# An MLP with its hidden units on partitions, its inner normalisation moved behind the down product

## The chip, the cores and the metric

The kernel runs on one core of a Trainium2 chip, as one program. The metric is the device time of one launch in microseconds (us), median of several runs. Five engines take part: TensorE (PE in the profile, its weight loads PEld), VectorE (DVE), ScalarE (ACT), GpSimd (POOL) and the DMA queues that SyncE (SP) issues. They wait for each other through semaphores only.

## The reference, cut to what matters

The program is four layers, each an attention and a feed-forward block with a residual, over x of 4 batches x 512 tokens x 128 features. Only the feed-forward block of layer 2 (an MLP) is changed. Its hidden layer has 512 units:

```
h  = layer_norm(layer_norm(x)) * ln1_g + ln1_b     # the outer block norm, then the MLP's own
u  = gelu(h @ w1 + b1)                              # 128 -> 512, w1 ternary-quantised
n  = (u - mean(u)) * rsqrt(var(u) + 1e-5) * ln2_g + ln2_b     # over the 512 units
x  = x + n @ w2 + b2                                # 512 -> 128, w2 ternary-quantised
```

Every one of the 2,048 tokens goes through it. In the inputs ln2_g, ln2_b, b1 and b2 are given as data and have to be applied.

## The kernel before, in words

The eight blocks run one after the other: a0, f0, a1, f1, a2, f2 (the MLP), a3, f3. Each block loops over the four batches, a batch being four tiles of 128 tokens. Each engine has its own hand-written order, and a block's first steps for the next block stand inside the end of the block before: `prep(stage, b, steps)` on DVE normalises X of batch b into `xn` in 17 numbered steps (0 and 1 statistics, 2 to 4 small arithmetic, 15 and 16 the normalised tiles; the POOL engine computes the root between, line 439). PE then transposes `xn` into bank `pb[6]` (line 928), and ACT copies it to `xnT`.

In the MLP before, tokens are on partitions after the up product. For each batch:

- DVE normalises twice (`prep2`, lines 2102 to 2110: 17 steps from X to `xn`, then the same from `xn` to `xn`), PE transposes four tiles, ACT makes `xnT` with scale and bias (line 842).
- PE, `up` (line 1330): for each tile a two-row product with the bias (1333) and a product 128 x 512 in f32 (1334) into `pb[0..3]`.
- ACT, gelu of each tile (849) into `big`; DVE, statistics over 512 units (1430, 1431), POOL the root, DVE `hidden_norm` (2124).
- PE, `turn` (1337): sixteen transposes a batch (1342) into `pb[4]`, `pb[5]`; ACT, `affine` (857): sixteen small activations with a scale and a bias each; PE, `down` (1346): a bias product (1348) and four products of 128 x 128 (1351) for each tile into `pb[7]`.
- DVE, `add` (2127): the result added to X (2130), which tells the next block.

Batches overlap by one: PE issues `up(b + 1)`, then `turn` and `down` of b, then the transposes of b + 2. `mlp_w` lies in `mw`, called `wq` once it is quantised. Between a2 and the loop POOL scales and splits the row `bd_row` for the last block (lines 515 to 521: a product, a cast and a subtraction over 1 x 1536). In the block a3, DVE's order holds softmaxes (1476, 1481), the divisions (1489, 1494), `prep` for the batch after next, and statistics for f3 (`send_ln`), whose roots POOL computes (`root_sent`).

Of the kernel before, what the change touches and what calls it, by code (L numbers as in the profile page):

```python
# [27 lines left out]
P = 128  # L28
# [99 lines left out]
def build(nc, x, ctx, attw, cols, rows, biases, router, moe_w, mlp_w, bdown, mask1, mask2, consts, out):  # L128
    stack = ExitStack()
    with stack:  # L130
# [6 lines left out]
        def sems(prefix, *names):  # L137
# [55 lines left out]
                           "tmp": sb(f"tmp_{i}", [P, TILES])} for i in "xh")  # L193
        minus_half = sb("minus_half", [P, TILES])
# [68 lines left out]
        hl_f = [hl[:, j, 0:2, :].bitcast(F32).rearrange("p a b -> p (a b)").rearrange("p (c t) -> p c t", t=P)  # L263
                for j in range(2)]

# [23 lines left out]
        M = sems("m", "ln", "xn", "ln2", "xn2", "xT_mm", "xT", "up", "gelu", "dve", "n", "nT_mm", "nT", "down", "x")  # L289
# [123 lines left out]
        def _(pool):  # L413
# [32 lines left out]
            def root_again(b):  # L446
                root(M["ln2"], LN_COUNT * b, norm_x)

            def root_hidden(b):
                root(M["dve"], ROOTED * b, norm_h)  # L450

# [62 lines left out]
            root_again(0)  # L514
            pool.wait_ge(A[2]["x"], BATCHES + ROUND0[2])
            pool.wait_ge(ld["pair"], 32)
            nc.gpsimd.tensor_tensor(bd_row, bd_row, scale64[0:1, :].to_broadcast([1, E3 * P]), ALU.mult)
            pool.drain()
            nc.gpsimd.tensor_copy(bd2[0:1, :], bd_row)
            pool.drain()  # L520
            nc.gpsimd.tensor_tensor(bd_low, bd_row, bd2[0:1, :], ALU.subtract).then_inc(pre["const"], 1)

            for b in range(BATCHES):
                if b + 1 < BATCHES:
                    roots("f2", b + 1)
                    root_again(b + 1)
                else:
                    roots("a3", 0)
                root_hidden(b)
            roots("a3", 1)  # L530
# [18 lines left out]
            roots("a3", 2)  # L549
            root_sent(0)  # L550
# [21 lines left out]
        def _(act):  # L572
# [15 lines left out]
            def turned(stage, b):  # L588

                if stage in (None, "f2"):  # L590
                    return
                s, r0 = SET[stage]
                act.wait_ge(s["xT_mm"], (b + r0) + 1)
# [243 lines left out]
            def mlp():  # L837
                s = M

                def prep(b):  # L840
                    act.wait_ge(s["xT_mm"], b + 1)
                    A_(xnT[:, :], pb[6][:, :], ACT.Identity, scale=col[:, C_G1:C_G1 + 1],
                       bias=col[:, C_B1:C_B1 + 1]).then_inc(s["xT"], 1)
# [17 lines left out]
                def body(b, left):  # L861

                    if left == 0:
                        query("a3", 0)
# [1387 lines left out]
```

## Time and profile before

| | us |
|---|---|
| median of 3 runs | 814.87 (814.49 to 817.47) |
| the profiled execution, device time | 818.61 |
| its span | 816.8 |
| PE, DVE, ACT, POOL busy | 658.7, 587.8, 406.1, 317.0 |
| the MLP, from the last product of a2 to the first maximum of a3 | 456.0 to 534.5 |

The span is read against time from its start; all places below are microseconds from there. The granted TensorE clock is 1.00 at 2.4 GHz and 0.50 at 1.2 GHz. A busy share is no limit by itself: in the MLP PE waits for a chain through DVE, POOL and ACT at one place, and computes at the lower clock at another.

### The profile page before, as it was taken

How to read it: one execution, taken by the hardware profiler on the slowest of the kernel's cores; microseconds unless marked ns; L12 is line 12 of the kernel's file. 1: busy time of each engine (PE TensorE's matmuls, PEld its weight loads, DVE VectorE, ACT ScalarE, POOL GpSimd, SP SyncE). 2: the span in 40 equal slices, each digit the busy share in tenths (PEclk: the TensorE clock that was granted, in tenths of full speed). 3: DMA queues.
4: the chain of work that ended last, by engine and by line, in shares of the span. 5: the costliest groups of instructions: out<-in, count | busy, mean ns of one | idle time of the engine just before them, and what ended most of it. 6: DMA issues, size and time to landing. Idle time of an engine off the chain costs nothing.

```text
span 816.8 us, 16520 instructions
## 1 busy us (share of the span) xinstructions
PE 658.7 (81%) x4721; PEld 427.4 (52%) x4721; DVE 587.8 (72%) x1880; ACT 406.1 (50%) x932; POOL 317.0 (39%) x335
## 2 busy tenths in 40 slices
PE   4599877869988888887799868899842999999991
PEld 3366534336554545554466335566632766766660
DVE  4888599986669677779877556567756667666773
ACT  1367533233675766765434235655411655666651
POOL 3333222100556746674300421101275477444441
PEclk9799699885899999999899569999855899999996
DMA  5032100000010111113990000000012122232214
GB/s 154 10 87 69 30 20 19 23 16 1 19 41 19 46 31 39 39 30 90 280 280 11 1 1 0 1 2 0 14 48 71 42 73 77 57 114 60 52 31 130
DMA packets 44374, 43.49 MB, mean 53 GB/s; under 512 B 7133, under 2 KB 42085, under 8 KB 44310
## 3 DMA queue, kind: packets, MB, share of 16 engines
q1 hardware_dynamic: 40470, 36.34, 16.7%
q0 software_dynamic: 3808, 6.36, 2.4%
q8 instruction: 32, 0.52, 0.3%
q14 instruction: 32, 0.26, 0.1%
q10 hardware_dynamic: 32, 0.00, 0.0%
HBM read 22.43 MB, written 21.74 MB: 54 GB/s over the span
## 4 chain that ended last, share of the span: by engine, by line
PE 45%; DVE 27%; issue 11%; ACT 8%; POOL 5%; DMA 2%; DVEq 1%; SPq 1%; ACTq 0%; POOLq 0%
PE pb L898 5%; PE pb L897 5%; PE pb L967 4%; PE pb L899 4%; PE pb L986 3%; PE pb L1334 3%; PE pb L1277 3%; DVE o L1945 3%; DVE xn L1443 3%; DVE o L1770 2%; PE pb L1280 2%; PE pb L977 2%; PE pb L946 2%; PE pb L1351 2%; DVE big L1984 2%
## 5 line engine op out<-in xcount | busy, mean ns | idle before, releaser
L501 POOL TENSOR_TENSOR hl<-big,hh 128x512 f16<-128x512 f32 x72 | 83.6, 1182 | 76.5 <-ACT hh L768 76.5
L802 ACT ACTIVATE big<-pb,col 128x128 f32<-128x128 f32 x284 | 81.3, 369 | 62.1 <-PE pb L899 43.3
L897 PE MATMUL pb<-W,hh 128*128 128x128 f16 (+2 forms) x352 | 79.0, 258 | 39.4 <-POOL hl L501 25.5
L439 POOL TENSOR_TENSOR rstd_x<-var_x,minus_half 128x4 f32<-128x4 f32 x32 | 32.3, 1010 | 196.2 <-DVE var_x L1440 196.2
L561 POOL DMA_INDIRECT made<-hl,big x71 | 71.3, 1005 | 82.5 <-DVE hl L2053 73.9
L898 PE MATMUL pb<-W,hl 128*128 128x128 f16 (+2 forms) x352 | 78.6, 257 | 0.0
L899 PE MATMUL pb<-W,hh 128*128 128x128 f16 (+2 forms) x352 | 78.4, 257 | 0.0
L472 POOL TENSOR_TENSOR W<-stage,W 128x384 f16<-128x384 f32 x56 | 52.4, 937 | 48.0 <-ACT stage L580 48.0
L897 PEld LDWEIGHTS pb<-W,hh 128*128 128x128 f16 x352 | 35.3, 100 | 63.3 <-POOL hl L501 23.2
L2046 DVE CAST hh<-big 128x512 f16<-128x512 f32 x71 | 31.3, 441 | 49.1 <-ACT big L802 49.0
L768 ACT ACTIVATE hh<-big 128x512 f16<-128x512 f32 x72 | 44.4, 630 | 44.8 <-DVE big L1984 44.8
L1984 DVE SCALAR_TENSOR_TENSOR big<-pb,big 128x512 f32<-128x512 f32 x72 | 46.8, 684 | 27.5 <-ACT big L765 20.1
L897 PE MATMUL pb<-hh,W 128*128 128x128 f16 x284 | 61.8, 230 | 4.0 <-DVE hh L2038 3.2
L897 PE MATMUL pb<-xhl,W 128*128 (+1 forms) x152 | 59.3, 390 | 5.7 <-DVE xhl L1745 2.9
L898 PE MATMUL pb<-hh,W 128*128 128x128 f16 x284 | 63.1, 231 | 0.1
L899 PE MATMUL pb<-hh,W 128*128 128x128 f16 x284 | 61.6, 225 | 0.0
L898 PE MATMUL pb<-xhl,W 128*128 (+1 forms) x152 | 59.4, 391 | 0.0
L611 ACT ACTIVATE big<-big 128x512 f32<-128x512 f32 x48 | 30.2, 629 | 58.5 <-DVE big L1481 58.3
L899 PE MATMUL pb<-xhl,W 128*128 (+1 forms) x152 | 59.3, 390 | 0.0
L967 PE MATMUL pb<-kbd,qT 128*128 128x512 f32 (+1 forms) x96 | 53.8, 647 | 0.5
L1277 PE MATMUL pb<-W,hh 128*128 x213 | 51.8, 279 | 1.9 <-DVE hl L2053 1.2
L1476 DVE TENSOR_REDUCE mx<-pb 128x16 f32<-128x512 f32 x48 | 32.9, 685 | 26.3 <-PE pb L967 14.1
(289 smaller groups left out, 1787.3 us busy)
## 6 DMA issues: line engine op xcount, KB each, us to landing
sent<-row SPq DMA_DIRECT2D x12, 1040.0 KB, 15.9
stage<-moe_w SPq DMA_DIRECT2D x56, 192.0 KB, 2.4
big<-sent SPq DMA_DIRECT2D x71, 65.0 KB, 1.8
kbd<-made SPq DMA_DIRECT2D x4, 768.0 KB, 5.3
made<-hl,big POOLq DMA_INDIRECT x71, 2.4
out<-X SPq DMA_DIRECT2D x4, 256.0 KB, 4.4
X<-x SPq DMA_DIRECT2D x1, 768.0 KB, 8.7
aw<-attw SPq DMA_DIRECT2D x1, 704.0 KB, 7.2
```

Of the source, the lines that this page charges most:

```text
L472: nc.gpsimd.tensor_tensor(WL[:, dst], scaled[n % 2][:, :], WH[:, dst], ALU.subtract) .then_inc(w["raw_used"], 1)
L501: nc.gpsimd.tensor_tensor(hl[:, j, at + c, :], big[:, j, at + c, :], hh[:, j, at + c, :], ALU.subtract).then_inc(s["split"], 1)
L561: nc.gpsimd.indirect_dma_start(made, bass.IndirectOffsetOnAxis(blk_id[u], 0), y3[u % Y_RING], None, bounds_check=ROWS * K3 - 1, oob_is_err ...
L768: A_(hh[:, j, at + c, :], big[:, j, at + c, :], ACT.Copy).then_inc(s["hh"], 1)
L802: A_(h3[u % H_RING][:, c, :], pb[u % 4][:, c * P:(c + 1) * P], ACT.Gelu, scale=1.0 / WSCALE, bias=col[:, bass.ds(C_BUP + c + 4 * e, 1)]).t ...
L897: mm(dst, sh, mh, start=start, stop=False)
L898: mm(dst, sl, mh, start=False, stop=False)
L899: return mm(dst, sh, ml, start=False, stop=stop)
L967: ins = mm(pb[t % 2][:, :], qT[:, t * P:(t + 1) * P], kbd[l][:, b, :, :].rearrange("p h k -> p (h k)"), start=True, stop=l != 2)
L1277: mm(pair, hh3[u % H_RING][:, c, :], both, start=c == 0, stop=False)
L1476: nc.vector.reduce_max(mx[:, t % 2, :], src, AX).then_inc(s["dve"], 1)
L1984: stt(big[:, j, at + c, :], pb[2 + c][:, :], 1.0 / WSCALE, big[:, j, at + c, :], ALU.mult, ALU.mult).then_inc(s["prod"], 1)
```

## The change

Hidden units are on partitions from the up product on: `wq` is the stationary operand, the 512 tokens of a batch are the moving one. The gelu takes b1 as a column per partition (`b1c`). The inner normalisation is applied to the result of the down product. With g2 folded into the rows of w2 and the mean over units taken out of its columns (`fold_affine`, `totals`, `fold_mean`: weights `w2` centred, once), the product of gelu(u) with `w2` needs only the factor rsqrt(var) per token. The mean comes from one more column of ones in `w2` (129 columns), the mean square from ACT's squares, summed by DVE (`add_squares`) and over partitions by products with one column of ones. ln2_b @ w2 + b2 is one row, added to X by POOL (`add_bias`). The two outer normalisations become one with another eps and factor (`twice`). The transposes of f2's batch 0 and its `xnT` move into the last batch of a2, and POOL's work on `bd_row` moves behind the root of a3's batch 2. The loops are written out.

```diff
+            def root_hidden(b, p):
+                pair = slice(2 * p, 2 * p + 2)
+                pool.wait_ge(M["dve"], 4 * (2 * b + p) + 3)
+                nc.gpsimd.tensor_tensor(norm_h["rstd"][:, pair], norm_h["var"][:, pair], minus_half[:, pair], ALU.pow)\
+                    .then_inc(M["dve"], 1)
+
+            def add_bias(b):
+                if b == 0:
+                    pool.wait_ge(M["folded"], 3)
+                pool.wait_ge(M["xn"], b + 1)
+                xs = X[:, TILES * b:TILES * (b + 1), :]
+                nc.gpsimd.tensor_tensor(xs, xs, bcast(b2, 1, TILES), ALU.add).then_inc(M["biased"], 1)
...
-            root_again(0)
...
+            roots("f2", 1)
             for b in range(BATCHES):
...
+                roots(*(("f2", b + 2) if b < 2 else ("a3", b - 2)))
+                add_bias(b)
+                root_hidden(b, 0)
+                root_hidden(b, 1)
...
             roots("a3", 2)
+            pool.wait_ge(A[2]["x"], BATCHES + ROUND0[2])
+            pool.wait_ge(ld["pair"], 32)
+            nc.gpsimd.tensor_tensor(bd_row, bd_row, scale64[0:1, :].to_broadcast([1, E3 * P]), ALU.mult)
...
             root_sent(0)
...
+                def gelu(b):
...
+                        A_(big[:, b % 2, c, :], pb[c][:, :], ACT.Gelu, bias=b1c[:, c:c + 1]).then_inc(s["gelu"], 1)
+
+                def square(b):
...
+                    for c in range(4):
+                        ins = A_(squares[:, c, :], big[:, b % 2, c, :], ACT.Square)
+                    ins.then_inc(s["square"], 1)
...
+                def totals():
+                    pe.wait_ge(s["folded"], 2)
+                    for c in range(4):
+                        mm(pb[7][:, 0:2 * P], ones[:, :], parts2[:, c, :, :].rearrange("p n d -> p (n d)"),
+                           start=c == 0, stop=False)
...
+                def down(b, p):
+                    if p == 0:
+                        pe.wait_ge(s["gelu"], 4 * b + 4)
+                    if b:
+                        pe.wait_ge(s["x"], b)
+                    else:
+                        pe.wait_ge(s["folded"], 3)
...
+                    pe.wait_ge(s["sum"], 2 * b + 2)
...
+                def add_squares(b):
+                    dve.wait_ge(s["square"], b + 1)
+                    tt(squares[:, 0:2, :], squares[:, 0:2, :], squares[:, 2:4, :], ALU.add).then_inc(s["sum"], 1)
+                    dve.wait_ge(s["sum"], 2 * b + 1)
+                    tt(oT[:, :], squares[:, 0, :], squares[:, 1, :], ALU.add).then_inc(s["sum"], 1)
...
+                def add(b, p):
+                    dve.wait_ge(s["dve"], 4 * (2 * b + p) + 4)
+                    if p == 0:
+                        dve.wait_ge(s["biased"], b + 1)
+                    for i in range(2):
+                        xs = X[:, TILES * b + 2 * p + i, :]
+                        ins = stt(xs, result(p)[:, i, 0:P], root[:, 2 * p + i:2 * p + i + 1], xs, ALU.mult, ALU.add)
...
+                bias_column()
+                fold_affine()
+                for b in range(BATCHES):
+                    stage, at = ("f2", b + 2) if b < 2 else ("a3", b - 2)
+                    prep(stage, at, *range(5))
+                    if b == 0:
+                        fold_mean()
+                    add_squares(b)
+                    norm_free(*(("f2", b + 1) if b < 3 else ("a3", 0)))
+                    prep(stage, at, 15, 16)
+                    statistics(b, 0)
+                    statistics(b, 1)
+                    add(b, 0)
+                    add(b, 1)
```

PE at the end of a2 and the beginning of the MLP, before. The rows with `kc,xn` are the transposes of the normalised x; `bias,ones` into 512 columns is the up bias, `mw,xnT` the up product; the branch opens the loop over batches:

```order
L1007 MATMUL pb<-kc,o 128x128 x4
L993 MATMUL pb<-bias,ones 128x512
L1000 MATMUL pb<-aw,oT 128x128 x4
L928 MATMUL pb<-kc,xn 128x128 x4
L1333 MATMUL pb<-bias,ones 128x512
L1334 MATMUL pb<-mw,xnT 128x512
L1333 MATMUL pb<-bias,ones 128x512
L1334 MATMUL pb<-mw,xnT 128x512
```

The same place in the change. `hh,ones` are the totals of the weights, `hh,big` the down product of a pair of tiles, `ones,oT` the sum of squares:

```order
L1001 MATMUL pb<-kc,o 128x128 x4
L987 MATMUL pb<-bias,ones 128x512
L994 MATMUL pb<-aw,oT 128x128 x4
L1334 MATMUL pb<-ones,bias 128x1 x4
L1329 MATMUL pb<-xnT,mw 128x512 x4
L922 MATMUL pb<-kc,xn 128x128 x4
L1341 MATMUL pb<-hh,ones 128x256 x4
L1343 MATMUL pb<-bias,ones 128x128
L1329 MATMUL pb<-xnT,mw 128x512 x4
L1356 MATMUL pb<-hh,big 128x129 x8
L1361 MATMUL pb<-ones,oT 128x1 x2
L922 MATMUL pb<-kc,xn 128x128 x4
```

Batch 0's transposes have left this place (they stand in front of the value products of a2's last batch), the second up product follows the first with the transposes and the totals between, and no transposes of the hidden layer are left.

POOL from the last roots of a2 on, before (`stage`, `aw` and `m2b` hold the row `bd_row` and its parts), and then in the change (`X<-X,hh` is `add_bias`):

```order
L439 TENSOR_TENSOR rstd_x<-var_x,minus_half 128x4 x4
L517 TENSOR_TENSOR stage<-stage,scale 1x1536
L519 CAST aw<-stage 1x1536
L521 TENSOR_TENSOR m2b<-stage,aw 1x1536
L439 TENSOR_TENSOR rstd_x<-var_x,minus_half 128x4 x2
L439 TENSOR_TENSOR rstd_h<-var_h,minus_half 128x4
```

```order
L443 TENSOR_TENSOR rstd_x<-var_x,minus_half 128x4 x5
L461 TENSOR_TENSOR X<-X,hh 128x512
L453 TENSOR_TENSOR rstd_h<-var_h,minus_half 128x2 x2
L443 TENSOR_TENSOR rstd_x<-var_x,minus_half 128x4
L461 TENSOR_TENSOR X<-X,hh 128x512
L453 TENSOR_TENSOR rstd_h<-var_h,minus_half 128x2 x2
```

The three operations on one partition have gone out of the MLP, and each batch has one full-width addition and three roots.

## Rows read from the trace of the kernel before

**Rows 1.** The page: span, and each engine's busy time

```profile
span 816.8 us, 16520 instructions
PE 658.7 (81%) x4721; PEld 427.4 (52%) x4721; DVE 587.8 (72%) x1880; ACT 406.1 (50%) x932; POOL 317.0 (39%) x335
```

**Rows 2.** Busy time by stretch: PE, PEld, DVE, ACT, POOL; then granted clock

```profile
456.00:467.00 11.00, 10.13 (x16) 2.81 (x14) 7.67 (x17) 3.85 (x5) 8.23 (x4) 0.50 0.00 1
467.00:484.00 17.00, 10.18 (x17) 2.87 (x16) 9.56 (x42) 2.96 (x5) 3.00 (x3) 0.52 0.00 0
508.00:523.00 15.00, 12.88 (x71) 7.91 (x69) 8.12 (x29) 8.97 (x21) 2.02 (x2) 1.00 0.00 0
534.00:575.50 41.50, 36.48 (x218) 25.52 (x218) 33.21 (x119) 20.89 (x38) 5.02 (x16) 1.00 0.00 1
592.00:640.00 48.00, 21.38 (x155) 17.29 (x156) 28.59 (x145) 11.47 (x30) 27.16 (x27) 0.51 0.20 55
```

**Rows 3.** The chain that ended last: start, us, what

```profile
453.96 2.01 PE pb L1000 x8
455.97 0.87 PE pb L928 x4
458.29 2.00 PE pb L1334 x2
471.64 1.02 POOL rstd_x L439
473.86 1.13 PE pb L928 x4
476.45 2.00 PE pb L1334 x2
512.56 1.05 PE pb L1334 x2
518.67 0.16 PE pb L1348
518.83 1.09 PE pb L1351 x8
523.11 0.45 PE pb L928 x4
```

**Rows 4.** The same chain's groups, PE, 425 to 456

```profile
L986 PE MATMUL pb<-vbd,big 128*128 128x36 f32 x64 | 7.8, 279 | 0.0
```

**Rows 5.** Timeline, POOL and DVE around 457: start, us, what

```profile
456.77 2.74 POOL L517 TENSOR_TENSOR stage<-stage,scale 1x1536 f32<-1x1536 f32 x1 [7.30 <-DVE X L1550]
461.54 3.08 POOL L521 TENSOR_TENSOR m2b<-stage,aw 1x1536 f16<-1x1536 f32 x1 [0.44 <-issue]
457.51 2.02 DVE L1433 TENSOR_TENSOR tmp_x<-stats_x 128x4 f32<-128x4 f32 x1
472.62 1.01 POOL L439 TENSOR_TENSOR rstd_h<-var_h,minus_half 128x4 f32<-128x4 f32 x1
472.69 1.12 DVE L1443 TENSOR_SCALAR xn<-xn,mean_x,rstd_x 128x128 f32<-128x128 f32 x4 [1.00 <-POOL rstd_x L439]
```

**Rows 6.** Single lines over the whole span: durations ns min/median/max

```profile
L501 POOL TENSOR_TENSOR hl<-big,hh x72: 1151/1158/1602, 210.6 to 391.5; 128x512 f16<-128x512 f32 x72
L2062 DVE TENSOR_TENSOR X<-X,kbd x12: 679/682/693, 784.1 to 813.4; 128x512 f32<-128x512 f32 x12
L2053 DVE SCALAR_TENSOR_TENSOR hl<-pb,big,hl x71: 335/345/349, 640.2 to 801.1; 128x128 f32<-128x128 f32 x71
```

**Rows 7.** Timeline of a3, POOL and DVE: start, us, what

```profile
542.05 1.02 POOL L439 TENSOR_TENSOR rstd_x<-var_x,minus_half 128x4 f32<-128x4 f32 x1 [6.61 <-DVE var_x L1440]
555.72 1.01 POOL L439 TENSOR_TENSOR rstd_h<-var_h,minus_half 128x4 f32<-128x4 f32 x1 [12.65 <-DVE var_h L1440]
534.46 0.69 DVE L1476 TENSOR_REDUCE mx<-pb 128x16 f32<-128x512 f32 x1 [0.17 <-PE pb L967]
548.95 0.59 DVE L1443 TENSOR_SCALAR xn<-X,mean_x,rstd_x 128x128 f32<-128x128 f32 x2
```

More of the change, by code:

```diff
@@ L588, in turned @@
             def turned(stage, b):
-                if stage in (None, "f2"):
+                if stage is None:
                     return
                 s, r0 = SET[stage]
+                if stage == "f2":
+                    act.wait_ge(s["xT_mm"], b + 1)
+                    A_(xnT[:, :], pb[6][:, :], ACT.Identity, scale=col[:, C_G1:C_G1 + 1],
+                       bias=col[:, C_B1:C_B1 + 1]).then_inc(s["xT"], 1)
+                    return
                 act.wait_ge(s["xT_mm"], (b + r0) + 1)
@@ L838, in mlp @@
                 s = M
[L840 to L843, printed above, removed]
-                def gelu(b, t, first=False):
-                    act.wait_ge(s["up"], TILES * b + t + 1)
-                    if not first:
-                        act.wait_ge(s["n"], TILES * (b - 1) + t + 1)
-                    A_(big[:, 1, t, :], pb[t][:, :], ACT.Gelu).then_inc(s["gelu"], 1)
@@ L1372, in mlp, with up @@
[L1372 to L1380 removed]
+                def up(b):
+                    pe.wait_ge(s["xT"], b + 1)
+                    if b:
+                        pe.wait_ge(s["gelu"], 4 * b)
+                    for c in range(4):
+                        mm(pb[c][:, :], wq[:, 0, c * P:(c + 1) * P], xnT[:, :], start=True, stop=True)\
+                            .then_inc(s["up"], 1)
@@ new lines, in mlp @@
+                pe.wait_ge(pre["quant"], 2)
+                bias_column()
+                up(0)
+                turn_normal("f2", 1)
+                totals()
+                for b in range(BATCHES):
+                    if b + 1 < BATCHES:
+                        up(b + 1)
+                    else:
+                        first_product("a3", 0)
+                    down(b, 0)
+                    if b + 2 < BATCHES:
+                        turn_normal("f2", b + 2)
+                    elif b + 1 < BATCHES:
+                        turn_normal("a3", 0)
+                    down(b, 1)
@@ new lines, in result, with statistics @@
+                def result(p):
+                    return pb[4 + p][:, 0:260].rearrange("p (t n) -> p t n", n=130)
+                def statistics(b, p):
+                    at, pair = 4 * (2 * b + p), slice(2 * p, 2 * p + 2)
+                    dve.wait_ge(s["down"], 2 * b + p + 1)
+                    ts_(var[:, pair], result(p)[:, :, P + 1], 1.0 / 512, EPS, ALU.mult, ALU.add)
+                    ts_(mean[:, pair], result(p)[:, :, P], 1.0 / 512, None, ALU.mult).then_inc(s["dve"], 1)
+                    dve.wait_ge(s["dve"], at + 1)
+                    stt(low[:, pair], mean[:, pair], -1.0, mean[:, pair], ALU.mult, ALU.mult).then_inc(s["dve"], 1)
+                    dve.wait_ge(s["dve"], at + 2)
+                    tt(var[:, pair], var[:, pair], low[:, pair], ALU.add).then_inc(s["dve"], 1)
```

224 lines of the change are left out of this document (72 added, 152 removed).

## The prediction

> **What bounds the kernel now.** I read the page first: PE is busy 81% of a span of 816.8 us [rows 1]. That says nothing of the MLP, so I cut the span into stretches and followed the chain that ended last through the MLP. Three different limits stand there. From 456 to 484 PE works at the lower clock, 0.50 [rows 2]: an up product costs 2.00 us instead of 1.05 [rows 3]. Inside it PE stands still from 468 to 473.9, because batch 1's second normalisation sits on DVE behind the gelu statistics of batch 0; the chain goes through a root on POOL at 471.64 and only then to the transposes at 473.86 [rows 3]. From 484 on PE has its full clock and is the bound in the main: in a batch of 15 us, 508 to 523, it is busy 12.9 [rows 2], the rest being waits for ACT's affine. The stage ends where a3's first maximum starts, 534.46 [rows 7]. I forecast that instant and shift everything behind it, since no timed event from outside (a load, a fill) stands in the chain later.
>
> **Part by part, the beginning.** Batch 0's four transposes leave the path at 456 (0.87 at the low clock [rows 3]), with ACT's `xnT` and the wait around it: before, the first up product starts at 458.29, 2.3 us after a2's last product ends at 455.97. In their new place, in front of the value products of a2's last batch, they cost PE 0.45 at full clock [rows 3]; the value products there are followed by waits for ACT and DVE, so I take 0.5 us of delay for a2. The bias column is four products of one column, at most a 128-column row's 0.22 each at half clock; I take 0.5 for all four. The first up product then starts at 456.0 + 0.5 + 0.5 = 457.0. Its bias products (0.53 each at this clock, four) are gone: 4 x 2.0 = 8.0, to 465.0. Four transposes, 1.1 [rows 3], to 466.1: `xn` of batch 1 was made in a2. Totals: 256 columns are half of an up product, 1.0 us each, with the bias 4.2, to 470.3. DVE's part of the folding (eight operations of 0.28, from 472.69's row of four in 1.12 [rows 5]) is done by 460 and hidden. Without that stall the second up product starts at 470.3 instead of 475.85.
>
> **The clock** decides how fast the rest goes. Before, the first stretch of PE work at 0.50, 457.7 to 468, did not bring the full clock back; the second, from 473.86, did at 483.3 (0.52 is the mean of 467 to 484 [rows 2]). After the change PE has no pause from 457 on. I take the return at 474.8, halfway between 466.4 (as long after the start as the second stretch took) and 483.3. Then 2.25 of the four up products run slow (4.5 us), 1.75 fast (1.85): the second `up` ends at 476.6.
>
> **The loop, PE.** `up(b+1)`: 4 x 1.05 = 4.2 [rows 3]. `down` of a pair: eight products of 129 columns, two halves each; before, four of 128 take 1.16 with the first fill and 1.09 behind another [rows 3], so 2.35 with the sixteen instructions. The two one-column products: the nearest rows are the 36-column ones, 64 instructions in 7.8 us [rows 4], 0.12 each, four of them 0.5. Transposes 0.45. A batch: 4.2 + 2 x 2.85 + 0.5 = 10.4, against 15.0. Gone per batch: sixteen transposes, eight bias products, ACT's sixteen affines.
>
> **The loop, DVE and POOL.** The down products write banks 4 and 5, which are free only when `add(b-1)` is done. Behind the end of the last down product: four small operations 0.6, root 1.0 [rows 3], two of four additions 0.55 (0.345 each alone, less overlapped [rows 6]), with handovers 2.3 us. In batches 1 and 2 an `up` of 4.2 covers that. DVE then does prep 1.5, the two sums of squares (512 columns take 0.68 [rows 6], so 1024 some 1.2: 1.9, with a wait 2.0) and `xn` 1.1: `xn` is ready 2.3 + 1.5 + 2.0 + 1.1 = 6.9 after the batch began, PE wants it at 4.2 + 2.85 = 7.05. It just fits, so a delay shows. Here POOL's `add_bias` enters: a POOL operation of 128 x 512 takes 1.16 [rows 6], and it falls on DVE's additions. That the two hold each other up stands at 457.51, where a DVE addition of 128 x 4 takes 2.02 us and ends with POOL's 2.74 [rows 5]. Bounds: 0 and 1.2 a batch; I take 0.6, since about half fits beside PE's own work: 4 x 0.6 = 2.4. ACT has 4 gelus, one `xnT`, 4 squares, about 6 us a batch, never the bound; the squares bring no second table load (the order has none), and their waits release DVE with time to spare.
>
> The roots do not hold DVE: four normalising operations at 472.69 take their usual 1.12 beside a root at 472.62 [rows 5]. The Trainium skill's GPSIMD Engine Reference, Specifications, says that the SBUF interfaces are shared and contended by VectorE instructions in a 2-port mode or with two SBUF inputs. By that rule those four would be held too, and eight roots more of 1 us in the loops would make the sum about 807; the trace agrees for the additions and not for the roots.
>
> **The last batch** has no `up`: the query product of a3 (1.1) covers only half of the 2.3. Then down 2.35; DVE's prep 1.5 and sums 2.0 after the 2.3 end at 5.8, the square products at 6.3, the second pair at 9.1, its additions at 11.4. End: 476.6 + 6.2 (batch 0 without up) + 2 x 10.4 + 11.4 + 2.4 = 517.4. Before 534.5: **17.1 us gained.**
>
> **Behind it.** POOL's work on `bd_row`, 7.9 us with its gaps (456.77 to 464.6), now follows the root of a3 at 542.05. The next POOL root is wanted at 555.6 [rows 7], so it hides there. But its last piece of 3.08 would run 547.9 to 551.0 in before's time, across DVE's `xn` at 548.95 [rows 7]; a piece of this kind held DVE 2 us [rows 5]. In a3 DVE's next maxima are on the chain. Bounds 0 and 3.1; I take 1.7, from 549.3 to 551.0. In the MLP the same work cost nothing, DVE waited for the gelu.
>
> **Sum.** 17.1 - 1.7 = 15.4. The profiled execution of 818.6 becomes 803.2. The median is 814.87, 3.7 lower, and I take the 15.4 off it: **799.5 us.**
>
> **Rivals.**
> 1. The clock returns early, at 466.4: totals and the second `up` run fast, the second `up` ends at 472.7, 3.9 us earlier. With no contention the loop adds 2.4. 793 to 797. For it: no pause, no two-row products. Against: the first stretch before failed.
> 2. The clock stays low until 483.3 as before: `up` ends at 478.3, and 5 us of down run slow, 4.2 us lost; with contention at its upper ends (2.4 and 1.4 more) 807.5. For it: that is what before shows for the same kind of products.
> 3. The serial chain through squares, sums and roots is longer than I count, 13 us a batch instead of 10.4: three batches, 8 us, and with the last batch's waits 10: 810, within 0.5% of before or little better.
> 4. Slower: the clock falls at the end of the MLP and stays down in a3. PE now pauses three times in the last batch (1.2, 1.6 and, for the exponential, some 2 us). In a3 PE is busy 36.5 of 41.5 us at full clock [rows 2], so half the length of a low stretch is lost. It decides from 31 us of low clock on (15.4 lost). The longest before, 592 to 640 [rows 2], would lose 24: 823. Against: PE at 12.9 of 15 keeps its clock, and most low stretches are short.
>
> **How the numbers follow.** Forecast (797 to 803) 0.47; early clock 0.13; late clock or full contention (803 to 808) 0.28; long chain 0.08; slower 0.04. A measurement of this kernel can tell some 0.5%, 4 us, from no change. Faster by over that, below 810.8: 0.92, the long chain being on both sides; within: 0.04; slower: 0.04. The range for 8 in 10 goes from rival 1's end to rival 2's: 792.5 to 808.
>
> **What would show it.** Right: the first up product near 457 and no PE pause over 1 us before the second ends; batches of 10 to 11.5 us by the down products; a3's first maximum near 517; a long `xn` operation in a3's first batch beside POOL's one-partition work. Wrong: the clock at 0.50 beyond 480 or again in a3; PE waiting for the sums of squares by more than 1 us in batches 1 and 2; DVE additions over 1 us longer than their columns ask.

## The result

The changed kernel takes **791.25 us** (median of 4 runs, 787.17 to 793.62) against 815.49 (814.49 to 817.47) for the kernel before, measured beside it: a ratio of 0.9685, 95% interval 0.9653 to 0.9718. The prediction said 799.5, range 792.5 to 808. The sign was right, the size was not: the time lies 1.3 us below the range, and 8.2 below the forecast. The profiled execution took 789.1 us. The page of the changed kernel, to be read beside [rows 1]:

```profile
span 787.3 us, 16247 instructions
...
PE 631.8 (80%) x4670; PEld 418.8 (53%) x4670; DVE 578.2 (73%) x1835; ACT 391.9 (50%) x884; POOL 323.2 (41%) x339
```

PE has 27 us less work and the same share. As before, nothing more can be read there. The busy time by stretch (PE, PEld, DVE, ACT, POOL, then granted clock) answers [rows 2]:

```profile
452.00:455.40 3.40, 3.40 (x14) 2.26 (x13) 1.82 (x8) 0.00 (x0) 0.00 (x0) 0.51 0.00 0
455.40:463.95 8.55, 8.55 (x28) 4.58 (x27) 4.88 (x20) 8.26 (x13) 2.28 (x2) 1.00 0.00 1
468.70:479.30 10.60, 8.72 (x54) 6.54 (x54) 7.45 (x28) 5.61 (x10) 4.55 (x4) 1.00 0.00 0
489.90:500.85 10.95, 7.80 (x48) 5.50 (x47) 9.07 (x36) 2.70 (x4) 5.26 (x5) 1.00 0.01 1
503.20:506.60 3.40, 3.40 (x11) 2.26 (x10) 1.22 (x4) 1.12 (x2) 0.00 (x0) 0.51 0.00 0
```

The lower clock, which before held from 452.6 to 483.3, lasts 3.4 us: it is gone before the second of the first four up products has ended. And in a batch of 10.6 us PE is busy 8.72, where [rows 2] has 12.88 of 15. The timeline of PE (start, us, what, and in brackets the idle time before it) says for whom it waits:

```profile
453.66 4.50 PE L1329 MATMUL pb<-xnT,mw 128*128 128x512 f32 x8
...
463.95 1.95 PE L1356 MATMUL pb<-hh,big 128*128 128x129 f32 x16
...
468.73 3.68 PE L1329 MATMUL pb<-xnT,mw 128*128 128x512 f32 x8
472.24 1.95 PE L1356 MATMUL pb<-hh,big 128*128 128x129 f32 x16
474.45 0.61 PE L1361 MATMUL pb<-ones,oT 128*128 128x1 f32 x4 [0.26 <-DVE oT L2129]
476.68 0.66 PE L922 MATMUL pb<-kc,xn 128*128 128x128 f32 x4 [1.62 <-DVE xn L1444]
...
479.32 3.68 PE L1329 MATMUL pb<-xnT,mw 128*128 128x512 f32 x8
```

The first up products start at 453.66 (458.29 before [rows 3]), the first down products at 463.95, and the loop turns in 10.59 us, 468.73 to 479.32. Four up products take 3.51 from their start to that of the next group, **0.88 each**, not 1.05. The transposes wait 1.62 us a turn for DVE's `xn`. The chain that ended last shows why (start, us, what):

```profile
480.92 0.61 DVE X L2151 x2
...
483.20 1.93 POOL rstd_x L443
485.23 1.99 DVE xn L1444 x4
487.26 0.66 PE pb L922 x4
487.92 1.79 PE pb L1356 x16
...
500.93 0.61 DVE mx L1477
```

A root of 1.93 and a normalisation of 1.99: before they took 1.02 [rows 3] and 1.12 [rows 5]. The loop now goes through DVE and POOL, as a serial chain.

**The ledger.** To compare kernels I measure the *stage*: from DVE's addition into `X` in a2's third batch (before 443.40, now 440.99) to a3's first maximum (534.46 [rows 7], now 500.85). It fell from 91.1 to 59.9 us, 31.2 gained where 17.1 were forecast. Behind it 4.2 us were lost (282.3 before, 286.5 now, to the end of the span), where 1.7 were forecast. Ahead of it 2.4 came without any change in the work: the clock's low stretches lay elsewhere. The ledger compares one execution of each kernel. The profiled one lay 3.7 us above the median before (818.61 and 814.87) and 2.2 below it now (789.1 and 791.25), so 5.9 of its 29.5 us are the luck of these two executions.

### The profile page after: what moved, and what is told of

The parts are those of the page before. It is cut to its first block, busy times and chain, and to the rows that moved or that the text cites. A ratio compares the mean times of both kernels' runs of the same rounds, so it can differ in the third digit from the quotient of the medians.

```text
span 787.3 us, 16247 instructions
## 1 busy us (share of the span) xinstructions
PE 631.8 (80%) x4670; PEld 418.8 (53%) x4670; DVE 578.2 (73%) x1835; ACT 391.9 (50%) x884; POOL 323.2 (41%) x339
## 4 chain that ended last, share of the span: by engine, by line
PE 41%; DVE 31%; issue 12%; POOL 6%; ACT 6%; DMA 1%; DVEq 1%; ACTq 0%; SPq 0%; POOLq 0%
PE pb L892 5%; PE pb L891 5%; DVE xn L1444 4%; PE pb L961 4%; PE pb L980 4%; PE pb L893 4%; DVE o L1945 3%; PE pb L1271 3%; DVE o L1770 2%; PE pb L971 2%; PE pb L1274 2%; PE pb L940 2%; POOL hl L512 2%; DVE big L1984 2%; POOL rstd_x L443 1%
## 5 line engine op out<-in xcount | busy, mean ns | idle before, releaser
L891 PE MATMUL pb<-W,hh 128*128 128x128 f16 (+2 forms) x352 | 79.3, 259 | 40.8 <-POOL hl L512 26.0
L891 PE MATMUL pb<-xhl,W 128*128 (+1 forms) x152 | 58.9, 387 | 4.4 <-DVE big L1984 1.6
L893 PE MATMUL pb<-hh,W 128*128 128x128 f16 x284 | 61.4, 223 | 0.0
L893 PE MATMUL pb<-xhl,W 128*128 (+1 forms) x152 | 58.6, 386 | 0.0
L892 PE MATMUL pb<-xhl,W 128*128 (+1 forms) x152 | 58.6, 386 | 0.0
L1444 DVE TENSOR_SCALAR xn<-X,mean_x,rstd_x 128x128 f32<-128x128 f32 (+1 forms) x112 | 51.2, 507 | 5.0 <-POOL rstd_x L443 5.0
```

Source lines behind the costliest of these rows:

```text
L891: mm(dst, sh, mh, start=start, stop=False)
L892: mm(dst, sl, mh, start=False, stop=False)
L893: return mm(dst, sh, ml, start=False, stop=stop)
L1444: ins = ts_(dst(t), src(t), mean[:, t:t + 1], rstd[:, t:t + 1], ALU.subtract, ALU.mult)
```

## The experiments

The main question was the clock, since no other term of the sum was so far off. Three theories stood: **K**, the kind of products (two-row products between the others keep the clock low); **S**, standing still (PE's gap before the first up product and its pause behind the fourth); **L**, luck of the run. Each kernel below is told by its median, its stage, and its low stretches in the MLP. The median is of one to ten executions; stage and stretches come from the profiled one.

**The kernel before without the two-row products**, `b_nobias`:

```
-  mm(pb[t][:, :], ones16[0:2, :], bias16[:, B_1:B_1 + 512], start=True, stop=False)
-  mm(pb[t][:, :], xnT[:, t * P:(t + 1) * P], wq[:, 0, :], start=False, stop=True)
+  mm(pb[t][:, :], xnT[:, t * P:(t + 1) * P], wq[:, 0, :], start=True, stop=True)
   (and b2's product in front of each down product likewise)
```

> The kernel before, without its two-row products: the rows b1 and b2 are left out of the up and the down products, so the result lacks them. Everything else, the two normalisations too, stands as it was. In the kernel before these products stand 16 times in front of an up product (0.53 us at half clock, 0.32 at full) and 16 times in front of a down product. Theory K (the kind of products keeps the clock low: short two-row products between the others): without them the clock returns in the first ten us of the MLP, as after the change; from a2's batch-2 addition to a3's first maximum 91.1 us become about 75 (9 us of products, 7 of clock). Theory S (the start and the pause keep it low: PE stands still before the first up product and again for 5.9 us behind the fourth): the low stretch stays near 25 to 30 us long, and 91.1 becomes 80 to 83. Theory L (luck: the clock's return follows nothing in the MLP): also 80 to 83, and low stretches that differ from run to run by more than 10 us. Whole kernel: K 799, S and L 804 to 807.

**One outer normalisation in place of two**, `b_once`, and once more as `b_once2`:

```
-  root_again(b + 1)                                    (POOL)
-  ln_step(step - 17, ..., xn[:, t, :], xn[:, t, :], M["xn2"])   (DVE)
+  more, eps = (1.0 + EPS, EPS * EPS / (1.0 + EPS)) if twice else (1.0, EPS)
```

> The kernel before with one outer normalisation in place of two, the result the same (its root takes both epsilons): root_again on POOL and the second subtraction and scaling on DVE are gone, while the transposes stay behind the first gelus. The pause of PE from 468.0 to 473.9 waited for these. Theory S (the start and the pause keep the clock low): the pause falls to under 2 us, the clock returns before the second up product, the low stretch falls from 30.7 to under 20 us, and 91.1 us from a2's addition to a3's first maximum become about 80. Theory K (the two-row products keep it low): the pause goes, the low stretch does not fall by more than the pause, 91.1 becomes 85 to 87. Whole kernel: S 804, K 809 to 811.

> The kernel before with one outer normalisation once more: the one kernel with two-row products whose clock came back 6.8 us after it fell (and fell again behind a pause, for 10.2). Theories K: its first stretch is 10 us or longer this time in at least this one of two; if it is 6.8 again, the two-row products alone don't set the length of the first stretch.

**The head of the change alone**, `b_early`, and without two-row products, `b_early_nobias`:

```
   (b_once, and)
-  for step in steps:
-      prep2(0, 17 + step)
+  prep("f2", 1, *steps)          (DVE, in a2; roots("f2", 1) on POOL before the MLP)
-  transposes(6, xn, s["xn"], s["xT_mm"], 0)     (PE, from the MLP into a2's last batch)
```

> The head of the change alone: the kernel before with one outer normalisation, and with the transposes of batch 0 and the normalised rows of batches 0 and 1 made in a2, so that the first up product starts as soon as a2's last product has ended. Hidden units stay on the free axis, the bias products stay. Theory S (start and pause keep the clock low): the clock returns within 5 us as after the change (its low stretch was 3.4 us), and 91.1 us become 72 to 76: 2.3 us of the start, 5.9 of the pause, 7 to 9 of the clock. Theory K (two-row products): the low stretch stays 20 us or more, 91.1 becomes 80 to 83. Whole kernel: S 797 to 801, K 804 to 808.

> The head of the change alone, and without the two-row products (b1 and b2 are left out, so the result lacks them). Both S and K expect the clock's early return, low stretch under 6 us, and 91.1 us become 65 to 70; S expects it 5 to 9 us faster than the head with the bias products (their time alone), K 12 to 16 us faster (their time and the clock). Theory L (luck) expects a low stretch of 10 to 30 us in one of these four kernels in a way that follows neither.

Together with the kernel before once more:

> The kernel before once more, for the spread of its low stretch (30.7 us, from 452.6 to 483.3). Theories K and S: 20 us or more again, stage 88 to 92. Theory L: under 15 us, stage 80 to 85.

Measured (the stretches of low clock are those at 0.50 from 449 us to a3's first maximum):

| kernel | median, us | stage, us | low clock, us |
|---|---|---|---|
| before, again as `b_same` | 815.5, 817.0 | 91.1, 91.1 | 30.7, 30.7 |
| `b_once`, `b_once2` | 811.4, 811.3 | 82.8, 84.5 | 6.8 + 10.2, 23.9 |
| `b_nobias` | 804.8 | 80.7 | 6.9 + 10.2 |
| `b_early` | 803.6 | 79.7 | 13.7 |
| `b_early_nobias` | 799.9 | 73.3 | 6.9 + 6.8 |
| changed, again as `a_same` | 791.3, 791.3 | 59.9, 63.8 | 3.4, 6.8 + 3.4 + 3.4 |

The windows of these runs, in the columns above: the kernel before again, `b_once2`, `b_early`, and three of `b_nobias`.

```profile
450.60:481.30 30.70, 22.32 (x40) 7.55 (x38) 16.91 (x59) 7.02 (x10) 11.23 (x7) 0.50 0.00 1
```

```profile
451.10:475.00 23.90, 21.47 (x38) 7.71 (x38) 13.92 (x41) 7.02 (x10) 10.27 (x6) 0.50 0.00 1
```

```profile
451.60:465.30 13.70, 13.01 (x25) 4.85 (x24) 2.73 (x6) 3.67 (x5) 7.27 (x3) 0.50 0.00 1
```

```profile
449.80:456.70 6.90, 6.03 (x14) 3.05 (x14) 5.29 (x12) 3.25 (x4) 4.81 (x3) 0.51 0.00 0
456.70:463.50 6.80, 1.39 (x4) 0.32 (x2) 4.60 (x17) 1.20 (x2) 3.43 (x2) 1.00 0.01 3
463.50:473.70 10.20, 6.37 (x10) 2.90 (x11) 5.72 (x29) 1.97 (x3) 2.99 (x3) 0.50 0.00 0
```

`b_same` and `b_once2` are one execution each; `b_early` lay from 800.2 to 806.8 us, `b_early_nobias` from 795.7 to 804.0.

What follows. In `b_early` PE was busy 13.0 of 13.7 us and the clock stayed low: standing still does not explain that, the products may. But 13.7 is what neither theory had (K 20 or more, S under 5), and the head alone had already shortened the stretch from 30.7. Without the two-row products the first stretch is 6.9 us, twice; but a second one came with a wait of PE (8.4 us for `xn` in `b_nobias`, 2.9 for ACT in `b_early_nobias`), as S has it. So both seem to act: K on how long a stretch lasts, S on whether another begins. In the sum of low clock `b_early_nobias` gained nothing on `b_early`, 13.7 us in both, and its stage is 6.4 us shorter (3.7 by the medians): the time of the products alone, as S had it (5 to 9), not K's 12 to 16. Both theories missed its stage (65 to 70 expected, 73.3 measured). In times S was the better guide for `b_nobias` (804 to 807) and K for `b_once` and `b_early`; the stages of `b_once` lie between them, 82.8 and 84.5. L is dead for the kernel before (30.7 twice), not for `b_once`: 6.8 with two-row products in one run, 23.9 in the other, and its ten times spread from 806.3 to 814.1. The head of the change as a whole is worth 11.4 us of stage (91.1 to 79.7).

**The two kinds of filler in the changed kernel.** If few rows keep the clock low, then putting a two-row product back, in front of each up product and overwritten by it, brings the long stretch back; one of 128 rows does not. K2 is the name of that reading, K1 that of its rival, by which any third product there does it.

```
    for c in range(4):
+       mm(pb[c][:, :], ones16[0:2, :], bias16[:, B_1:B_1 + 512], start=True, stop=True)   (a_filler)
+       mm(pb[c][:, :], tri16[:, :], bcast(ident16[:, :], 1, TILES), start=True, stop=True)   (a_fill128)
        mm(pb[c][:, :], wq[:, 0, c * P:(c + 1) * P], xnT[:, :], start=True, stop=True)
```

> The changed kernel with a two-row f16 product of 512 columns in front of each of the 16 up products, overwritten by it, so that the result is the same: the kind of products that the kernel before had there. It costs its own time: 0.55 us each at full clock with the change between the forms (before's up products stood 1.37 apart with it, the changed kernel's stand 0.88 apart), 4.4 us in the two head groups, and 1 to 2 in the two loop batches, where PE has 1.9 us of waits each; 59.9 us from a2's addition to a3's first maximum become 65 to 67. Theory K (two-row products between the others keep the clock low): the low stretch of 3.4 us becomes 10 us or more, and the stage 70 to 75. Theory S (only standing still keeps it low): 3.4 stays. Whole kernel: S 796 to 798, K 801 to 806 (after: 791).

> The two-row filler once more. Theories K1 and K2: a low stretch of 13.6 us again (10.2 at least), stage near 67.7. Theory L (luck of the run): 3.4 or 6.8 us, stage 64 to 65.

> The changed kernel with a filler in front of each of the 16 up products as before, of 512 columns and f16, but of 128 rows instead of two; it is overwritten and the result is the same. Its time and its change between the forms are those of the two-row filler. Theory K2 (it is the few rows that keep the clock low: TensorE is busy, but nearly empty, for a quarter of the time at half clock): the low stretch in the head is 3.4 or 6.8 us as without a filler, the stage from a2's addition to a3's first maximum 62 to 65, whole kernel 793 to 796. Theory K1 (it is the change between the forms, or any third product there): 13.6 us low as with the two-row filler, stage 67 to 68, whole kernel 798.

Two rows, `a_filler`: 798.48 us (795.32 to 799.06), the second time 799.48; stage 67.7 both times, low stretch 13.6 both times. The stretch is as K expected, the stage and the time lie between S's and K's. Its window, and three rows of PE at full clock:

```profile
451.80:465.40 13.60, 12.91 (x28) 4.84 (x28) 4.45 (x23) 3.94 (x5) 1.01 (x1) 0.50 0.00 1
```

```profile
469.25 0.39 PE L1329 MATMUL pb<-bias,ones 2*128 2x512 f16 x1
469.57 1.12 PE L1330 MATMUL pb<-xnT,mw 128*128 128x512 f32 x2
470.62 0.39 PE L1329 MATMUL pb<-bias,ones 2*128 2x512 f16 x1
```

128 rows, `a_fill128`: 788.91 us (788.21 to 789.80), stage 61.4, low stretch 3.4:

```profile
452.50:455.90 3.40, 3.40 (x14) 1.88 (x13) 2.23 (x10) 0.00 (x0) 0.00 (x0) 0.51 0.00 0
```

```profile
456.91 0.38 PE L1329 MATMUL pb<-ident,tri 128*128 128x512 f16 x1
457.13 1.02 PE L1330 MATMUL pb<-xnT,mw 128*128 128x512 f32 x2
457.99 0.38 PE L1329 MATMUL pb<-ident,tri 128*128 128x512 f16 x1
```

Two things come out of this. The first is the clock. The same sixteen products, of the same columns and type, leave it low for 13.6 us when they have two rows, both times, and for 3.4 with 128 (6.8 in the second kernel with them, below). So in this place it is not a third product or the change of type (K1), it is K2. Two rows and 128 also differ in the values multiplied (`ones` and `bias`, `ident` and `tri`); no run separates these. In time the two kernels lie 9.6 us apart by their medians and 7.2 by their ratios to the kernel before (0.9746 and 0.9658, intervals 0.970 to 0.979 and 0.962 to 0.969), with 6.3 between their stages in one execution of each; no work outside the stage differs. The time of `a_fill128` is even below K2's 793 to 796.

The second is the price of my 1.05. Start to start, the up product takes 1.05 between two of the two-row products and 0.86 between two of 128 rows; the filler itself takes 0.32 and 0.22. Beside the 0.88 of the changed kernel a two-row product costs 0.49 in all where it stands, not its 0.32. `a_filler` and `b_early` have besides the same low stretch (13.6 and 13.7) and the same products in front of the up products, so they price the rest of the new layout: 79.7 to 67.7, 12.0 us of stage, in one execution of each (the medians, 803.6 and 798.5, lie only 5.1 apart).

**A pause put back**, `a_pause`: DVE writes an unused tile eight times, and PE waits for it behind the first four up products.

```
+  for n in range(8):
+      dve.wait_ge(s["folded"], 2 + n)
+      nc.vector.memset(idle[:, :], 0.0).then_inc(s["folded"], 1)
   up(0)
+  pe.wait_ge(s["folded"], 10)
   turn_normal("f2", 1)
   (and the later waits for `folded`, 3 before, are for 11)
```

> The changed kernel with a pause of PE behind the first four up products, where the kernel before had one of 5.9: PE waits for eight idle writes of DVE, some 3 to 5 us beyond the time at which it would go on. The result is the same. Theory S: the clock falls again behind the pause, for 7 to 14 us, so the stage grows by the pause and half of that: 59.9 becomes 67 to 72. Theory K: the pause alone costs its length, no low stretch follows, 63 to 65. Whole kernel: S 799 to 803, K 795 to 796.

799.51 us, stage 68.6. The wait, and the windows behind it:

```profile
465.05 0.66 PE L923 MATMUL pb<-kc,xn 128*128 128x128 f32 x4 [3.98 <-DVE idle L2165]
```

```profile
465.60:469.00 3.40, 3.40 (x10) 2.22 (x8) 0.00 (x0) 2.85 (x5) 0.00 (x0) 0.50 0.00 0
469.00:486.00 17.00, 15.12 (x87) 10.92 (x87) 12.90 (x44) 8.35 (x13) 6.73 (x5) 1.00 0.00 1
```

S is right that the clock falls behind the pause, and wrong here on the length: 3.4 us, not 7 to 14 (in `b_nobias`, with its wait of 8.4 us, it was 10.2). Against `a_same` below, which has the same 13.6 us of low clock in all (6.8 + 3.4 + 3.4 in both), the stage is 4.8 us longer, 4.0 of them the pause. The whole kernel says more: its four times, 798.1 to 799.9, lie 8.2 us above the changed kernel's median, 6.9 by the ratios (0.9767 and 0.9681). That is S's 799 to 803 and twice the pause. So a pause costs its length and, on the mean of several executions, some 3 us more; that these are the clock's is likely and not shown.

**The luck of the run**, `a_same`: the changed kernel again.

> The changed kernel once more, for its spread: its first four times lay from 787.2 to 793.6, and two kernels with the same work up to 452 us (the two without the row's addition and with the one-partition row earlier) had a low stretch of 6.8 us there instead of 3.4, and one of 27 instead of 17 us near 190. Theory L (the clock's low stretches shift by a few us from run to run, for the same work): the stretch at 452 comes out as 3.4 or 6.8 us, and the time anywhere in 787 to 794, median 790 to 792. If it were fixed by the program: 3.4 us again, the stage from a2's addition to a3's first maximum 59.9, span 787.

791.32 us (786.80 to 793.88), so the result holds; the profiled execution took 793.5, its stage 63.8 with three low stretches:

```profile
452.30:459.10 6.80, 6.11 (x20) 3.69 (x21) 3.45 (x16) 0.96 (x2) 0.00 (x0) 0.50 0.00 0
...
479.60:483.00 3.40, 2.94 (x14) 2.94 (x15) 0.86 (x6) 1.78 (x4) 0.71 (x1) 0.51 0.00 0
...
493.30:496.70 3.40, 3.40 (x16) 3.21 (x16) 0.42 (x4) 2.14 (x5) 0.03 (x1) 0.50 0.00 0
```

The same program, 10.2 us more of low clock, 3.9 us more of stage. In the 13 profiles of kernels that have no two-row product in front of an up product (`b_nobias` and `b_early_nobias` among them) the first stretch was 3.4 us four times and 6.8 to 6.9 nine times, never longer; in the seven that have it, 6.8 once and 13.6 to 30.7 six times.

**The additions on POOL.** Without them, `a_noadd`, and with them ahead of the root, `a_addfirst` (twice):

```
-  roots(*(("f2", b + 2) if b < 2 else ("a3", b - 2)))
-  add_bias(b)                                             (a_noadd: this line, and DVE's wait for it)
+  if b:
+      add_bias(b)
+  roots(*(("f2", b + 2) if b < 2 else ("a3", b - 2)))
+  if b == 0:
+      add_bias(b)
```

> The changed kernel without POOL's addition of the row (normalisation's offset through the down weights, and b2) to the four batches of X, so the result lacks this row. It prices the contention in the loop. Theory C (the additions hold DVE, and DVE sets the loop): the four-operation normalisation takes 1.1 instead of 1.98 us, the batch period falls from 10.58 to 9.5 to 9.8, the stage from 59.9 to 56.5 to 58. Theory R (POOL's root sets it, held by DVE's long sum: 1.92 instead of 1.01): the period does not fall by more than 0.3, the stage stays at 59 to 60. Whole kernel: C 788 to 789, R 790 to 791.

> The changed kernel with POOL's addition of the row to batch b moved ahead of the root of that loop turn (from batch 1 on), so that it runs beside DVE's additions and statistics instead of beside the normalisation; the result is the same. Theory C (contention with DVE's two-input and scaling operations alone): the normalisation takes 1.1 instead of 1.98 us, DVE's statistics are not held, the period falls from 10.58 to 9.7, the stage by 1.5 to 2: the whole kernel 1.5 to 2.5 us below the kernel of the same call. Rival (the hold only moves to DVE's additions into X, 0.6 each, or to its statistics): the period stays at 10.3 to 10.6, whole kernel the same within 1 us.

> The changed kernel with the row's addition ahead of the root once more, to tell its gain from the luck of the clock: 786.9 against 791.3 in its first call, of which the loop's period explains 0.85 us for each of three turns. If that is all, it is 788.5 to 789.5 this time; if the shorter waits also spare low stretches (none from 460 to 562 us in its first profile, two of 3.4 in the unchanged kernel's), 785.5 to 788 again.

The rows of the changed kernel, POOL and DVE; then those of `a_noadd`; then those of `a_addfirst`:

```profile
483.04 1.22 DVE L2127 TENSOR_TENSOR hl<-hl 128x1024 f32<-128x1024 f32 x1
483.20 1.92 POOL L443 TENSOR_TENSOR rstd_x<-var_x,minus_half 128x4 f32<-128x4 f32 x1 [2.32 <-DVE var_x L1441]
485.10 1.26 POOL L461 TENSOR_TENSOR X<-X,hh 128x512 f32<-128x512 f32 x1
485.23 1.98 DVE L1444 TENSOR_SCALAR xn<-X,mean_x,rstd_x 128x128 f32<-128x128 f32 x4 [0.24 <-POOL rstd_x L443]
```

```profile
475.76 1.92 POOL L443 TENSOR_TENSOR rstd_x<-var_x,minus_half 128x4 f32<-128x4 f32 x1 [2.31 <-DVE var_x L1440]
477.79 1.12 DVE L1443 TENSOR_SCALAR xn<-X,mean_x,rstd_x 128x128 f32<-128x128 f32 x4 [0.25 <-POOL rstd_x L443]
```

```profile
483.84 1.28 POOL L461 TENSOR_TENSOR X<-X,hh 128x512 f32<-128x512 f32 x1
483.91 0.61 DVE L2154 SCALAR_TENSOR_TENSOR X<-pb,rstd_h,X 128x128 f32<-128x128 f32 x2 [0.27 <-POOL rstd_h L453]
486.19 1.93 POOL L443 TENSOR_TENSOR rstd_x<-var_x,minus_half 128x4 f32<-128x4 f32 x1 [1.06 <-DVE var_x L1444]
488.23 1.11 DVE L1447 TENSOR_SCALAR xn<-X,mean_x,rstd_x 128x128 f32<-128x128 f32 x4 [0.26 <-POOL rstd_x L443]
```

C holds: without the additions the normalisation takes 1.12 and the turn 9.73 us; with the additions beside DVE's additions out of PSUM and its statistics, nobody is held, 1.11 and 9.74. But POOL's root takes 1.92 beside DVE's long sum in all three kernels, where elsewhere it takes 1.01 [rows 7]. The moved addition makes the **fastest kernel** of all that leave nothing out, 786.88 (783.30 to 789.72) and 787.02 us (782.49 to 789.97), the first 4.4 below the changed kernel measured beside it, more than C's 1.5 to 2.5. Execution by execution the two still overlap. The turn explains 2.1 of it, the difference of the stages at equal low clock (59.9 and 57.8 with 3.4 us); the rest would be the clock: neither profile has a low stretch between 460 and 543 us, `a_same` three. `a_noadd` took 787.55, less than either theory said; its stage, 59.0 with 6.8 us of low clock, is that of `a_addfirst`.

Do shorter waits spare low stretches? In the five profiles with the addition in its first place and no filler (the changed kernel twice, `a_pause`, `a_bdback`, `a_bdiota`) PE waits 1.6 us for the loop's `xn` ten times, and four of these waits are followed by 3.4 us of low clock. In the five with the addition moved or left out it waits at most 0.8, also ten times, and none is. `a_addfirst2`, at 787.02, lies where this reading put it (785.5 to 788). That speaks for the shorter waits; ten and ten do not show it.

Fillers of 128 rows on top of the moved addition, `a_addfirst_fill128`:

> The row's addition ahead of the root, and the 128-row filler in front of each up product; the result is the same. The filler costs 0.2 us each: 1.6 us in the head, nothing in the loop while PE has 1.0 us of waits a turn. Theory K2 as a gain (a fuller TensorE keeps its clock): the stretch in the head is 3.4 us rather than 6.8, which gives back 1.7 us and later stretches some more, so 784 to 787. Rival (the 3.4 us of the first run with this filler were luck): 6.8 us, stage 60.5 instead of 59.0, whole kernel 787.5 to 789.5.

791.33 us (786.09 to 794.41), stage 60.5, first stretch 6.8 and another of 3.4 at 507, in a3: the rival was right, and the time is worse than it said, 4.4 above the moved addition alone. A fuller TensorE is no gain by itself. That `a_fill128` lay 2.4 below the changed kernel was no property of the filler, or one that this run could not repeat.

**The one-partition row on POOL.** Back ahead of the MLP's additions, `a_bdback`; or in POOL's idle time at the MLP's end, `a_bdiota`, also with the moved addition, `a_addfirst_bdiota` (the same seven lines at three places).

> The changed kernel with POOL's scaling and splitting of the one-partition row (2.74, 1.45, 3.09 us in a3's first batch) back ahead of the MLP's additions, as in the kernel before; the result is the same. In a3 it held DVE's normalisation by 2.07 us (2.66 instead of 0.59). If that is the whole of its price: time behind a3's first maximum 286.5 falls to 284.5. In the MLP POOL is then busy until 462 to 464, its first addition of the row wants to begin at 461.7, so the stage grows by 0 to 2. Whole kernel: 789 to 791. Rival: it moves nothing behind the first maximum (a3 waits for ACT and PE as much), and the stage grows by 1 to 2: 792 to 793.

> The changed kernel with POOL's work on the one-partition row (2.74, 1.45, 3.09 us) between the MLP's end and a3's second normalisation root, where POOL stood idle for 7.58 us (502.1 to 509.7), instead of behind that root. Theory C: the normalisation of 2.66 us in a3 (2.07 held) takes 0.6 again; what DVE does from 502 to 510 is maxima, statistics and subtractions that read PSUM, which are not held, so a3 ends 1 to 2 us earlier than in the kernel of the same call. Rival: DVE's maxima and statistics in 502 to 510 are held, or the root is late by more than 0.5 us, and nothing or up to 3 us is lost.

> Both moves together. If they are independent, the sum of the two: by theory C 3 to 4 us below the kernel of the same call, 787 to 788; by the rivals the same within 1.5 us, or slower.

`a_bdback` took 796.29 us, 5 more than the changed kernel and worse than both theories. The rows of DVE, POOL and PE in it, and behind them DVE's in the changed kernel:

```profile
458.44 8.19 DVE L2114 TENSOR_SCALAR hh<-mw,col 128x128 f32<-128x128 f32 x8
458.54 2.78 POOL L528 TENSOR_TENSOR stage<-stage,scale 1x1536 f32<-1x1536 f32 x1 [8.01 <-DVE X L1550]
466.69 3.25 PE L1341 MATMUL pb<-hh,ones 128*128 128x256 f32 x8 [3.43 <-DVE hh L2114]
```

```profile
454.25 1.65 DVE L2114 TENSOR_SCALAR hh<-mw,col 128x128 f32<-128x128 f32 x8
```

Eight scalings of the folding take 8.19 instead of 1.65 us: all three pieces of POOL's work hold them, PE waits 3.43, and the clock falls behind the wait. In the kernel before nothing of DVE's was wanted there (two of its operations on four columns were held, 2.02 [rows 5] and 1.41 at 459.72). `a_bdiota` (791.33) gained nothing, and `a_addfirst_bdiota` (791.48) lies 4.6 above the moved addition alone, with the same stage, 59.0; in a3 the normalisation is indeed 0.60 again, but something else is held:

```profile
507.96 3.09 POOL L545 TENSOR_TENSOR m2b<-stage,aw 1x1536 f16<-1x1536 f32 x1
509.45 1.63 DVE L1434 TENSOR_TENSOR tmp_x<-stats_x 128x4 f32<-128x4 f32 x1
517.67 0.60 DVE L1444 TENSOR_SCALAR xn<-X,mean_x,rstd_x 128x128 f32<-128x128 f32 x2
```

It is 2.76 us in the other kernel, for an operation on four columns whose usual 0.16 stands in any other batch. The maxima and statistics beside it were not held, as expected. The expectation had overlooked the small operations.

## Why the prediction was wrong in size

**Sum.** Of the 31.2 us of stage 17.1 were forecast. The 14.1 missing are in three places: before the first up product 0.9, from there to the first down product 9.3 (19.6 forecast, 10.3 measured), and in the loop with the last batch 3.9 (40.8 and 36.9). The other execution, `a_same`, has 10.2 missing; the medians are 8.2 off.

**The clock, the step that failed.** "I take the return at 474.8": it came at 455.4 (459.1 in `a_same`). At full clock my own prices give 11.0 for the 19.6 (two groups of 4.2, totals 2.1, transposes 0.45); the measured ones give 9.5, and the lower clock cost 0.8 there. So 7.8 of the 9.3 are the clock and 1.5 the prices, mostly that of the up product. Counted from the stage's start, the return was forecast at 31.4 us and came at 14.3 (16.0 in `a_same`); in the kernel before it comes at 39.9. Two steps lead from there. With the new head alone, or with the two-row products put back into the change, it comes at 22.9 (`b_early`, `a_filler`, `a_filler2`): about my own early bound of 466.4, which is 23.0, where I took halfway to the late one. The rest, 22.9 to 14.3 or 16.0, goes with the two-row products. The error there was to carry the behaviour of one stretch over: that 457.7 to 468 "did not bring the full clock back" went with its products, one in five of the time with two rows, and these are what the change takes out. I had both as arguments for rival 1 ("no pause, no two-row products") and gave it 0.13. The range ended at 792.5, just under that rival's own 793 to 797, and rival 1 itself was priced with the dear up product.

**The price of an up product, mis-sized.** 1.05 was a row from between two-row products; it is 0.88 without (0.86 with a full filler). Down pairs with their one-column products were costed at 2.85 and take 2.15.

**The loop, right in size for a wrong reason.** 11.0 a turn forecast, PE the bound and 0.6 for the additions; measured 10.6, PE with 1.9 us of waits, DVE and POOL the bound. Rival 3's mechanism was there, without its price. From the turn's start `xn` took 7.9 us (479.32 to 487.21), not 6.9: 0.87 for the held normalisation, where I took 0.6, and 0.2 for the root, which held to 1.92 no longer ends under the sums (485.10 and 484.98). PE wanted it not at 7.05 but at 6.3, its products being cheaper. The two errors went opposite ways, and that the turn came out near was luck.

**The roots.** "The roots do not hold DVE" is right in every run. But DVE holds the roots: 1.92 instead of 1.01. The Trainium skill's GPSIMD Engine Reference, Specifications, names the shared SBUF interfaces and DVE instructions in a 2-port mode or with two SBUF inputs. That fits which of DVE's operations were held by POOL's work or held it: the sums of two SBUF tiles, the scaling of SBUF tiles and some operations on 128x4, never the statistics, the maxima, or those with an operand in PSUM (0.61 beside POOL's 1.28). One kind of row stands against it: a normalisation beside a root is not held (1.12 [rows 5]). The 807 that I worked out from it in the prediction was wrong in whom it made wait. And the opening's "wait for each other through semaphores only" is not the whole of it: these two engines also hold each other where no semaphore stands between them.

**The first start.** Right: 0.9 us earlier than forecast, as a2 was delayed less and the bias column takes 0.2 for four.

**Behind the stage, right.** 1.7 was forecast for POOL's one-partition work, by a long `xn` in a3's first batch, and there it stands:

```profile
515.10 3.09 POOL L556 TENSOR_TENSOR m2b<-stage,aw 1x1536 f16<-1x1536 f32 x1
515.87 2.66 DVE L1444 TENSOR_SCALAR xn<-X,mean_x,rstd_x 128x128 f32<-128x128 f32 x2
519.06 0.59 DVE L1444 TENSOR_SCALAR xn<-X,mean_x,rstd_x 128x128 f32<-128x128 f32 x2
```

2.07 us held. From a3's first maximum to the end of the span, ten profiles with the work in this place have 282.4 to 286.9 (mean 284.9), seven of kernels laid out as before 282.1 to 283.2 (mean 282.6): 2.3 on average, with the clock's scatter in it; `a_bdback`, with the work moved away, has 283.4. What the prediction lacked was that the new head has no room for this work at all (`a_bdback`).

**Rival 4** (the clock falls in a3 and stays): it fell, which I had named as a sign of being wrong, but for 3.4 us at 503.2, as short as the forecast's side assumed.

## What to carry to other kernels

Before a low clock is carried over into a forecast, ask what the products under it were and what PE waited for: a bias product of two rows costs 0.49 us beside an up product of 0.88, and in this head the clock's return came 7 to 9 us later with them. A duration from a chain contains its neighbour; take it start to start, and from a place where the neighbour will be the new one. When an engine is relieved, look at the two next ones together: what POOL and DVE hold from each other is set by where in the turn they meet, and moving one addition by one place was worth as much as leaving it out.

## What was not expected of the hardware

- With the same columns and type, fillers of two rows left the clock low for 13.6 us in both runs, though TensorE was busy 12.9 of them; with 128 rows it came back after 3.4 and 6.8, once each.
- One program differs from itself by 10 us of low clock between two executions (`a_same` and the first profile); at half speed that is 5 of the 7 us between its fastest and slowest times, 787 to 794.
- POOL's work on a single partition held DVE's work on 128 partitions by 6.5 us (8.19 instead of 1.65); an operation on four columns took 2.76 instead of 0.16.
- The long hold works in both directions: POOL's root of four columns takes 0.9 us more beside a DVE sum of 1.22.
- Open: why `b_once` had its clock back after 6.8 us in one run and after 23.9 in the other, with the same two-row products; and whether shorter waits spare low stretches in the loop, as ten waits against ten suggest; and what the values in the two-row products have to do with the clock.
